# Fused attention and top-k expert block on one core: how the negated row maximum reaches the transposed scores

### What does this kernel compute?

```python
def _L0_attn_ref(x, Wq, bq, Wk, bk, Wv, bv, Wo, bo, gamma, beta):   # x: (32, 256, 128), 16 heads of 8 lanes
    h = x + _positional_encoding(s, d, x.dtype)[None, :, :]
    q = (h @ Wq + bq).reshape(b, s, H, DH)
    k = (h @ Wk + bk).reshape(b, s, H, DH)
    v = (h @ Wv + bv).reshape(b, s, H, DH)
    scores = jnp.einsum('bshd,bthd->bhst', q, k) / np.sqrt(DH)
    attn = jax.nn.softmax(scores, axis=-1)
    out = jnp.einsum('bhst,bthd->bshd', attn, v).reshape(b, s, d)
    y = h + (out @ Wo + bo)
    ...                                                             # layernorm of y, times gamma, plus beta
x = x + _layernorm(_L0_attn_ref(_layernorm(x), ...))
x = x + _layernorm(_L0_ffn_ref(_layernorm(x), ...))                 # 8 experts, each takes its top 64 tokens of a batch
```

### What was edited?

The three parts of the negated maximum are no longer written into qks, and the rows of ones go. The transposed parts stay in a tile nmT of their own (128 partitions, two buffers), copied out of PSUM by ScalarE behind slot 5. Each of the four matmuls of L771 now leaves its bank open, and a second matmul adds to it: its weights are `picker[rows, i]`, a constant 64x128 block that holds ones in the three rows of head i, and its moving data the 64 rows of nmT for that half. The order within a slot becomes two score matmuls, two picking ones, two score matmuls, two picking ones.

```diff
@@ -224,9 +220,11 @@
             nm = sa("nm", [P, 2, ST, H])
-            nm_part = sa("nm_part", [P, ST, 2, 3, HH], BF16)
+            nm_part = sa("nm_part", [P, ST, 2, HALF], BF16)
             nm_rest = sa("nm_rest", [P, ST, H])
-            nmT = sa("nmT", [3 * H, S], BF16)
+            nmT = sa("nmT", [P, 2, S], BF16)
+            pick_sum = sa("pick_sum", [P, HH])
+            picker = sa("picker", [P, HH, P], BF16)
             o_aug = sa("o_aug", [P, 2, S])
@@ -371,12 +365,6 @@
                             sp.dma_start(scratch(x1_dram, b, cc), x1[:, cc % 2]).then_inc(x1_stored[cc % 2], 16)
-                        b, cc = batch(q, c, 1)
-                        if live(b, cc):
-                            sp.wait_ge(misc_free, add(misc_use(q, c, "nmT"), 1))
-                            for f in range(2):
-                                sp.dma_start(qs[HALF * f + MROW:HALF * f + MROW + 3, cc], nmT[3 * HH * f:3 * HH * (f + 1)]
-                                             ).then_inc(nm_spread[cc], 16)
@@ -393,6 +381,7 @@
                     pool.memset(vst[:], 0.0).then_inc(v_done, 1)
+                    pool.memset(nm_part[:], 0.0).then_inc(consts, 1)
                     pool.iota(iota[:], pattern=[[1, S]], base=0, channel_multiplier=0,
@@ -454,20 +443,19 @@
                             rest = nm_rest[:].rearrange("p t (f i) -> p t f i", f=2)
+                            parts = [nm_part[:, :, :, a * HH:(a + 1) * HH] for a in range(3)]
                             pool.wait_ge(max_done, nth(bm, cm, 8, 8))
                             if has_prior(bm, cm, 1):
-                                pbm, pcm = batch(bm, cm, -1)
-                                pool.wait_ge(nm_spread[pcm], add(32 * pbm, 32))
+                                pool.wait_ge(misc_full, add(misc_use(*batch(q, c, -1), "nmT"), 1))
                             settled(pool)
-                            pool.tensor_copy(nm_part[:, :, :, 0], v).then_inc(nm0_done, 1)
+                            pool.tensor_copy(parts[0], v).then_inc(nm0_done, 1)
                             pool.wait_ge(nm0_done, nth(bm, cm, 1, 1))
-                            pool.tensor_tensor(out=rest, in0=v, in1=nm_part[:, :, :, 0], op=ALU.subtract).then_inc(nmr_done, 1)
+                            pool.tensor_tensor(out=rest, in0=v, in1=parts[0], op=ALU.subtract).then_inc(nmr_done, 1)
                             pool.wait_ge(nmr_done, nth(bm, cm, 1, 1))
                             settled(pool)
-                            pool.tensor_copy(nm_part[:, :, :, 1], rest).then_inc(nm1_done, 1)
+                            pool.tensor_copy(parts[1], rest).then_inc(nm1_done, 1)
                             pool.wait_ge(nm1_done, nth(bm, cm, 1, 1))
-                            pool.tensor_tensor(out=nm_part[:, :, :, 2], in0=rest, in1=nm_part[:, :, :, 1],
-                                               op=ALU.subtract).then_inc(nm2_done, 1)
+                            pool.tensor_tensor(out=parts[2], in0=rest, in1=parts[1], op=ALU.subtract).then_inc(nm2_done, 1)
                         if live(b2, c2):
@@ -575,6 +564,9 @@
                         slot(q, c, 5)
+                        if live(bm, cm):
+                            act.wait_ge(misc_full, add(misc_use(q, c, "nmT"), 1))
+                            nc.scalar.copy(nmT[:, cm % 2], misc[:, 0:S // 2].bitcast(BF16)).then_inc(misc_free, 1)
                         slot(q, c, 6)
@@ -610,9 +602,13 @@
-                    for n in range(NB4):
-                        for f in range(2):
-                            dve.memset(ks_f32[HALF * f + ONES:HALF * f + KROWS, n], PAIR).then_inc(ones_done, 1)
+                    dve.wait_ge(consts, 7)
+                    lines = ident[:].rearrange("p (f n) -> p f n", f=2)[:, :, 0:3 * HH]
+                    dve.tensor_reduce(out=pick_sum[:], in_=lines.rearrange("p f (a i) -> p i f a", i=HH), axis=AX.XY, op=ALU.add
+                                      ).then_inc(picker_done, 1)
+                    dve.wait_ge(picker_done, 1)
+                    dve.tensor_copy(picker[:], pick_sum[:].rearrange("p (i a) -> p i a", a=1).broadcast_to([P, HH, P])
+                                    ).then_inc(picker_done, 1)
                     dve.wait_ge(v_done, 1)
@@ -705,12 +699,6 @@
                                 norm_stats(1, b1, c1, y)
-                            if k == 11 and live(bm, cm):
-                                dve.wait_ge(misc_full, add(misc_use(q, c, "nmT"), 1))
-                                if has_prior(bm, cm, 1):
-                                    pb, pc = batch(bm, cm, -1)
-                                    dve.wait_ge(nm_spread[pc], add(32 * pb, 32))
-                                dve.tensor_copy(nmT[:], misc[0:3 * H, 0:S // 2].bitcast(BF16)).then_inc(misc_free, 1)
                             if k == 12 and live(b1, c1):
@@ -744,12 +732,13 @@
                 def _(pe):
-                    pe.wait_ge(consts, 5)
+                    pe.wait_ge(consts, 7)
                     pe.wait_ge(small_loaded, 16 * NSMALL)
...
                     pe.wait_ge(turned, 2)
+                    pe.wait_ge(picker_done, 2)
@@ -762,14 +751,20 @@
                             if u == 0:
-                                pe.wait_ge(nm_spread[c], add(32 * q, 32))
+                                pe.wait_ge(misc_free, add(misc_use(*batch(q, c, -1), "nmT"), 1))
                             if u >= 2 or has_prior(q, c, 1):
                                 pe.wait_ge(exp_done, nth(q, c, 8, u - 1))
-                            for g in (0, 2, 1, 3):
-                                f, i = hs[g]
-                                rows = slice(HALF * f, HALF * f + KROWS)
-                                last = nc.tensor.matmul(ps_st[u % 2][:, g], ks[rows, c, i, kt * P:(kt + 1) * P],
-                                                        qs[rows, c, i, :], start=True, stop=True)
+                            for n in range(2):
+                                for g in (n, 2 + n):
+                                    f, i = hs[g]
+                                    rows = slice(HALF * f, HALF * f + MROW)
+                                    nc.tensor.matmul(ps_st[u % 2][:, g], ks[rows, c, i, kt * P:(kt + 1) * P],
+                                                     qs[rows, c, i, :], start=True, stop=False)
+                                for g in (n, 2 + n):
+                                    f, i = hs[g]
+                                    rows = slice(HALF * f, HALF * (f + 1))
+                                    last = nc.tensor.matmul(ps_st[u % 2][:, g], picker[rows, i], nmT[rows, c % 2],
+                                                            start=False, stop=True)
                             last.then_inc(st_done, 1)
@@ -825,8 +820,8 @@
                                 for t in range(ST):
-                                    last = nc.tensor.transpose(misc[0:3 * H, t * P // 2:(t + 1) * P // 2].bitcast(BF16),
-                                                               nm_part[:, t].rearrange("p f a h -> p (f a h)"), identb[:])
+                                    last = nc.tensor.transpose(misc[:, t * P // 2:(t + 1) * P // 2].bitcast(BF16),
+                                                               nm_part[:, t].rearrange("p f n -> p (f n)"), identb[:])
                                 last.then_inc(misc_full, 1)
...
                                 slot_av(q, c, u - 1)
```

More of the change, by code:

```diff
@@ L22 @@
 MROW = NPROD * DH
-KROWS = MROW + 3
-ONES = 32
 HALF = 64
 HH = H // 2
-PAIR = 1 + 0x3F80 / 2 ** 23
 NB4 = 4
@@ L121, in build @@
         consts = sem("consts")
-        ones_done = sem("ones_done")
         carried = sem("carried")
@@ L242, in build @@
             stats = [sa(f"stats{n}", [P, ST, 6]) for n in range(4)]
-            ks_f32 = ks.bitcast(F32)
             mv = [sa(f"mv{n}", [P, ST, 2]) for n in range(4)]
@@ L276, in build @@
             spread = [sem(f"spread{n}") for n in range(NB4)]
-            nm_spread = [sem(f"nm_spread{n}") for n in range(NB4)]
             x1_stored = [sem(f"x1_stored{n}") for n in range(2)]
@@ L293, in build @@
             bvo_done, bvo_ps = sem("bvo_done"), sem("bvo_ps")
-            v_done, turned, logit_done = sem("v_done"), sem("turned"), sem("logit_done")
+            v_done, turned, logit_done, picker_done = sem("v_done"), sem("turned"), sem("logit_done"), sem("picker_done")
             nm0_done, nmr_done, nm1_done, nm2_done = (sem(f"nm{n}_done") for n in range(4))
@@ L355, in run @@
                                 settled(sp)
-                            else:
-                                sp.wait_ge(ones_done, 2 * NB4)
                             newest = -1
@@ L527, in run @@
                         b1, c1 = batch(q, c, -1)
+                        bm, cm = batch(q, c, 1)
                         b3, c3 = batch(q, c, 3)
@@ L668, in run @@
                     def run(q, c):
-                        bm, cm = batch(q, c, 1)
```

(1 more changed line is left out.)

### What did one profiled run look like?

How to read it: one execution, slowest core, us unless ns; L and a number is a source line. 1 busy time by engine, 2 the same in 40 slices (tenths; PEclk the granted TensorE clock), 3 DMA queues, 4 the chain that set the end, 5 groups by cost and what they waited for, 6 DMA issues and landing times. The chain is left out here.

```text
span 1356.3 us, 26097 instructions
## 1 busy us (share of the span) xinstructions
PE 981.2 (72%) x8734; PEld 602.2 (44%) x8734; DVE 726.3 (54%) x1733; ACT 597.9 (44%) x1036; POOL 482.1 (36%) x1012
## 2 busy tenths in 40 slices
PE   2456765765766577556766766847999998999996
PEld 1122322322332233223222322325887887888886
DVE  3434654654555456445655554847747447447443
ACT  2134544653554455444544554737226225325321
POOL 4212443443345335433543452443206006005104
PEclk9997877887777777777777787968999999999998
DMA  5654343244234323433343243002001001101001
GB/s 138 77 81 66 47 54 57 46 53 60 39 47 55 56 39 52 53 53 39 50 54 54 47 58 44 30 28 63 2 9 60 28 10 53 36 1 52 28 1 47
DMA packets 102868, 63.34 MB, mean 47 GB/s; under 512 B 7936, under 2 KB 100736, under 8 KB 102784
## 3 DMA queue, kind: packets, MB, share of 16 engines
q1 hardware_dynamic: 96256, 55.94, 25.8%
q10 hardware_dynamic: 6528, 6.29, 2.3%
HBM read 23.66 MB, written 12.58 MB: 27 GB/s over the span
## 5 line engine op out<-in xcount | busy, mean ns | idle before, releaser
L665 DVE TENSOR_REDUCE nm<-ps_s 128x4 f32<-128x1024 f32 x256 | 312.8, 1222 | 380.6 <-PE ps_s L784 379.3
L518 ACT ACTIVATE probs<-ps_st 128x1024 f32<-128x1024 f32 x256 | 259.8, 1024 | 280.0 <-PE ps_st L771 279.9
L771 PE MATMUL ps_st<-qks 51*128 51x256 bf16 x1024 | 117.2, 314 | 255.7 <-DMA qks<-nmT 255.7
L799 PE MATMUL ps_av<-probs,vst 128*32 128x256 f32 x2048 | 191.7, 451 | 7.2 <-ACT probs L518 5.2
L771 PEld LDWEIGHTS ps_st<-qks 51*128 51x128 bf16 x1024 | 30.7, 98 | 326.5 <-DMA qks<-nmT 215.5
L1157 ACT ACTIVATE silu<-ps_g 128x512 f32<-128x512 f32 x128 | 76.7, 599 | 186.9 <-PE ps_g L1344 186.8
L1269 DVE TENSOR_TENSOR hid<-silu,ps_u 128x512 f32<-128x512 f32 x128 | 87.7, 687 | 131.4 <-PE ps_u L1344 128.2
L784 PE MATMUL ps_s<-qks 48*128 48x256 bf16 x1024 | 119.1, 317 | 35.3 <-DVE nm L665 17.7
L412 POOL TENSOR_SCALAR veps<-mv 128x2 f32<-128x2 f32 x128 | 28.4, 222 | 289.3 <-DVE mv L644 176.1
L1356 PE MATMUL ps_d<-wd_sb,hid 128*64 128x128 f32 x2048 | 115.3, 273 | 2.2 <-DVE hid L1269 2.2
L1356 PEld LDWEIGHTS ps_d<-wd_sb,hid 128*64 128x64 f32 x2048 | 111.5, 137 | 7.5 <-issue 5.7
(11 more groups left out here) (170 smaller groups left out, 1724.4 us busy)
## 6 DMA issues: line engine op xcount, KB each, us to landing
qks<-qk_part SPq DMA_DIRECT2D x384, 64.0 KB
x_in<-x SPq DMA_DIRECT2D x32, 128.0 KB, 5.4
x_res<-x SPq DMA_DIRECT2D x32, 128.0 KB, 4.9
x_scratch<-x SPq DMA_DIRECT2D x32, 128.0 KB, 7.0
xn_scratch<-xn SPq DMA_DIRECT2D x32, 128.0 KB, 1.7
xn_rows<-xn_scratch SPq DMA_DIRECT2D x32, 128.0 KB, 2.1
x_rows<-x_scratch SPq DMA_DIRECT2D x32, 128.0 KB, 2.2
out<-res SPq DMA_DIRECT2D x32, 128.0 KB, 1.9
```

What stands on the lines that cost most here:

```text
L518: nc.scalar.activation(probs[:, u % 4], ps_st[u % 2][:], ACT.Exp, scale=SCALE).then_inc(exp_done, 1)
L665: dve.tensor_reduce(out=heads2[:, :, pair:pair + 2], in_=ps_s[:], axis=AX.X, op=ALU.max, negate=True).then_inc(max_done, 1)
L771: last = nc.tensor.matmul(ps_st[u % 2][:, g], ks[rows, c, i, kt * P:(kt + 1) * P], qs[rows, c, i, :], start=True, stop=True)
L799: last = nc.tensor.matmul(ps_av[32 * g:32 * g + 32, f], vst[:, c, kt, HH * f + i], probs[:, u % 4, g], start=(s2 == 0 and kt == 0), stop=( ...
```

### How fast was the old version?

| what | value |
|---|---|
| median of 3 runs | 1355.9 us |
| profiled execution, its own time | 1358.48 us |
| span of the profiled execution | 1356.3 us |
| granted TensorE clock, mean over the span | 0.848 of full |
| busy TensorE matmuls / weight loads | 981.2 us (72%) / 602.2 us (44%) |
| busy VectorE / ScalarE / GpSimd | 726.3 us (54%) / 597.9 us (44%) / 482.1 us (36%) |
| granted clock from 500 to 530 us | 0.73 |
| granted clock from 840 to 1356 us | 0.95 |
| matmuls of L771, first and last start | 77.8 and 885.5 us |

### What was predicted before the run?

It took the attention steps to be bound by TensorE's wait for the maximum's two DMAs, with the spreading-DMA loop close behind. 1356 - 256 - 45 + 51 + 15 = 1121 us; predicted 1120 us, range 1080 to 1170.

### Did it help?

Faster: a run takes 17.9% less time than it did.

The kernel takes 1112.32 us after the change (median of 4, 1111.18 to 1115.46); 4 runs of the kernel before beside it gave 1355.81 us. The ratio is 0.8212, with a 95% interval of 0.8191 to 0.8234. The forecast was 1120 us, 1080 to 1170.

A forecast was written before the change was run, and what follows sets the result against it.

The forecast's parts named there:

- the wait that was taken away: Head of each attention step: TensorE's wait for the maximum's two DMAs, about 8.2 us at 31 steps; all 256 us go.
- other three terms: Attention steps, beside the 256 us wait: higher clock -45 us, added matmuls per slot +51 us, qk_part rewrite loop +15 us.
- The picking matmuls: Four added per slot, half of 0.39 us each slot as array halves overlap: 1.6 us per step, +51 us in all.
- The second loop: ScalarE's cast into qk_part waits for the spreading DMAs: loop about 18 us, half a microsecond per step allowed, +15 us.
- the clock: First two slots of a step run at the high clock without the standstill: estimated 1.5 us per step, -45 us in all.
- The strongest rival of the forecast: Spreading DMAs set the 26.8 us step, so the wait only moves to them: about 1370 us; slower was given 0.03.

### Why was the prediction right?

The forecast was 1120 us, and the kernel took 1112.3.

**The main cause is the wait that was taken away.** Before the change TensorE stood still for 255.7 us in all, at the head of 31 steps, until two small DMAs had landed. They were issued behind twelve larger ones and a store, and in the step shown before landed 6.9 us after the first was issued (519.66 to 526.53). The forecast took the whole 256 us off. With that wait alone put back into the changed kernel (the DMAs issued again and waited for, all matmuls as changed) it took 1359.95 us; with the same DMAs issued and nobody waiting it took 1114.11 us. The difference is 245.8 us, and the gain of the change is 243.5 us. The rest of the change brings nothing while the wait stands: the kernel before, run beside these two, took 1349.96 us, 10 us less than the changed one with the wait.

The forecast's other three terms added up to +21 us (-45, +51, +15). What remains between 255.7 and the measured 243.5 is +12 us. That the sum was good to 9 us is luck: the errors of these three terms cancelled.

**The picking matmuls: forecast +51 us, measured nothing.** Taken out of the changed kernel, 1024 matmuls fewer, they left the time at 1114.19 us, with a ratio to before of 0.8247 (0.8202 to 0.8291) against 0.8212 with them. The forecast had right how long they run: two halves of the array work side by side, and in the timeline of the changed kernel pairs follow at 0.11 us. It went wrong in putting that time on the path. It is covered twice. The step is set by the loop of the spreading DMAs, below. And in the slots TensorE would otherwise wait for VectorE's maximum: with that loop opened by a second buffer, leaving the picking matmuls out gave 1035.98 us against 1040.14, a difference within the intervals; the waits of TensorE's weight loads for that maximum then grew from 8.0 to 27.1 us in 320.

The Trainium skill says under "TensorEngine Tiling (Array Packing)", Key Properties, that tiles of the array operate independently and in parallel; by that rule, the trace agrees, with two 256-column matmuls of different halves starting every 0.11 us.

**The second loop: forecast +15 us, measured +72 us.** The forecast named it: ScalarE may not rewrite qk_part before the DMAs that read it have landed. It put the loop at about 18 us, "as long as the new step", and allowed half a microsecond. The loop was sized nearly right: the changed kernel's steps take 18.55 us from cast to cast, and the cast is released 7.4 us after the last of the twelve DMAs has been issued (418.53 to 425.93). The other side of the comparison was mis-sized. Without the loop a step takes 15.72 us: with two buffers of qk_part, and nothing else changed, the kernel took 1040.14 us. So the loop costs 2.8 us per step in that stretch; over all 31 steps, from the first cast to the last, it is 75.6 us (568.2 against 492.6), and the changed kernel is still held by it.

**Why a free step is 15.7 and not 18 us: mainly the clock.** A step before took 26.6 us, of which 8.6 us were the wait (129.3 us at 15 steps between 200 and 600 us), so 18.0 us were work. The first two slots ran at the granted clock's lower level (1.2 GHz) after the standstill: from the first slot to the third were 6.47 us. In the kernel with two buffers, which stays at the upper level (2.4 GHz, granted clock 1.00 from 200 to 520 us), they take 4.12 us (305.67 to 309.79). The difference, 2.35 us, makes 15.65 of the 18.0 us. The forecast had 1.5 us, 45 us in all, without a working, and then added the picking matmuls to come back to 18. The clock's part was tested on the old kernel, with 24 matmuls of the identity in each standstill and the wait left in place. In five steps late in the attention part a step took 23.1 us, against 25.5 us for the same five steps without the added matmuls, 2.4 us less. The whole time fell by 1.2 to 2.2% only, 17 to 29 us, and the added matmuls brought stops of their own in the looped part. So the direction is shown; the size of 2.35 us per step, 73 us in 31 steps, rests on the traces and not on a whole time. With it the terms add up to 1355.8 - 256 - 73 + 72 = 1099 us, 13 us short of the measured 1112.3. The kernel with two buffers says the same: it took 315.7 us less than the one before, of which 256 are the wait, and 60 are left for the clock and all else, where 73 were worked out for the clock alone. The 13 us are not assigned to anything.

Under "TensorE: Matmul & The Clock Gate", Part 1, the Trainium skill says that TensorE runs at 1.2 GHz when it has been idle and at 2.4 GHz when it has been busy; by that rule, the trace agrees, in both directions. Before the change the granted clock was 0.50 from 520 to 529 us, through the standstill and behind it, and four matmuls took 0.61 us there; they took 0.39 us once the standstill was filled.

**The other side.** The strongest rival of the forecast was that the spreading DMAs themselves set the 26.8 us, for a time of 1370 us. They do set the new step, but at 18.55 us; the rival had the right place and the wrong size. It could have been priced from the trace of before: the cast stands at 507.37, the last spreading DMA is issued at 518.85, and from 526.5 us on the DMA engines move nothing (share 0.00 to 529 us, against 0.72 from 523 to 526), which bounds that loop at 19.1 us.

### What carries over to other kernels?

When a wait at the head of a step goes, look for the next loop that closes over the same step, and compare it with the step as it would be without either: work time less what the clock gives back. Here that was 15.7 us against a loop of 18.55, and one more buffer was worth three tenths of the change. Price added instructions of an engine only after asking whether it would otherwise wait in that place: here TensorE was 99% busy by the profile (317 us of 320), and a sixth of its matmuls could go with no change of time clear of noise, its busy time falling by 6%. Two small DMAs with a consumer right behind them cost 8 us per step here, and nothing that could be measured when nobody waited.

### What did the runs show of the hardware that was not expected?

- Added matmuls can hold the clock up. With the picking matmuls the granted clock was 0.95 between 200 and 600 us, without them 0.88; a sixth fewer matmuls took only 2% off TensorE's busy time (353.1 to 345.7 us in 400). The time was the same, since the loop of the spreading DMAs sets the step in both.
- Matmuls added to a loop body can stop TensorE for a reason that is no wait. In the old kernel with identity matmuls added in each standstill TensorE stood for 2.6 to 6.7 us at four places between 200 and 600 us, put down to "issue", and nowhere from 610 to 800 us. The four places are the four jumps back of a loop of five passes; a pass is four steps. The page of the profile counts 1.54 MB on the instruction queue there, and 0.85 MB in the kernel before. The Trainium skill says under "Runtime: NRT & Kernel Launch", Instruction fetch mechanics: "Branching breaks sequential prefetch." By that rule, the trace agrees, but no run isolates it.
- Whether the 7.4 us from the last spreading issue to the release of the cast are transfer or completion stays open. The queues carried the same bytes at 83 GB/s in steps of 15.7 us, where they had carried 70 GB/s in steps of 18.55 us, so their rate was not the limit of the changed kernel.
